# An embedding-sum kernel on one core: the engines' programs without a block, and a first load of 14 tiles in place of 16

### What does this kernel compute?

```
mask = (x > 0)                              # 1024 x 20000, from int32
ev = mask @ emb_w                           # 1024 x 16
rowsq = sum(emb_w * emb_w, axis=1)
second = 0.5 * (sum(ev * ev, axis=-1) - mask @ rowsq)
y = g_bias + mask @ bias_w + second[:, None]
```

### Which lines change?

The block is gone. Its four functions are plain functions now, which are called one after another at the end of `fm_kernel` with the engine as argument; each engine's instructions are written straight behind the barrier of line 238. The branches at the head and the closing barrier are no longer there.

The first x load carries 14 tiles instead of 16, with the remainder 58368 B a partition, and the load that held 12 tiles holds 14. The loads between them keep 16 tiles and begin two tiles earlier in x. The buffers keep their sizes and places.

```diff
-LOADS = [(c % SLOTS, 0, CHUNK) for c in range(8)] + [(2, 0, 12), (0, 0, 8), (1, 0, 4), (1, 4, 2), (1, 6, 1)]
+LOADS = [(0, 0, 14)] + [(c % SLOTS, 0, CHUNK) for c in range(1, 8)] + [(2, 0, 14), (0, 0, 8), (1, 0, 4), (1, 4, 2), (1, 6, 1)]
...
-        block = ctx.enter_context(nc.Block(no_gpsimd_drain=True))
-
...
-        @block.sync
-        def _(sp):
+        def sync_program(sp):
             sp.dma_start(scratch[:, 0:ROWS * COLS], w_all).then_inc(s_w, 16)
-            sp.dma_start(x_first[:, :], x_all[:, 0:QCOLS + CHUNK * BATCH]).then_inc(s_x[0], 16)
+            first = QCOLS + LOADS[0][2] * BATCH
+            sp.dma_start(x_first[:, 0:first], x_all[:, 0:first]).then_inc(s_x[0], 16)
...
-        @block.gpsimd
-        def _(pool):
+        def gpsimd_program(pool):
...
-        @block.vector
-        def _(dve):
+        def vector_program(dve):
...
-        @block.tensor
-        def _(pe):
+        def tensor_program(pe):
...
+        sync_program(nc.sync)
+        gpsimd_program(nc.gpsimd)
+        vector_program(nc.vector)
+        tensor_program(nc.tensor)
```

### What did one profiled run look like?

The page is one execution under the profiler, slowest core; times in us unless marked ns, Lnnn a source line. Parts: engine busy times, 40 slices in busy tenths (PEclk is TensorE's granted clock), DMA queues, the critical chain, the costliest instruction groups (busy, mean ns, idle before and its releaser), DMA issues.

```text
span 199.9 us, 2991 instructions
## 1 busy us (share of the span) xinstructions
PE 69.0 (34%) x1264; PEld 58.1 (29%) x1264; DVE 107.1 (54%) x93; POOL 0.4 (0%) x5
## 2 busy tenths in 40 slices
PE   0000137304710570067007600750175027337363
PEld 0000036204610460055006500640164026325253
DVE  0699379108900980197029602950494059267795
POOL 0000000000000000000000000000000000000000
DMA  6999999999999999999999999999999999999990
GB/s 217 484 426 426 426 459 459 446 420 472 472 420 420 420 420 420 420 420 420 420 420 498 446 408 472 472 420 433 420 420 420 420 452 393 413 420 436 408 390 26
DMA packets 2721, 83.31 MB, mean 417 GB/s; under 512 B 416, under 2 KB 672, under 8 KB 928
## 3 DMA queue, kind: packets, MB, share of 16 engines
q1 hardware_dynamic: 2720, 83.30, 96.9%
HBM read 83.30 MB, written 0.00 MB: 417 GB/s over the span
## 4 chain that ended last, share of the span: by engine, by line
DMA 82%; DVE 15%; PE 1%; SPq 1%; issue 0%
DMA x_ring<-x_all 82%; DVE masks L125 14%; PE acc L175 1%; SPq L91 0%; DVE sums L161 0%; SPq L90 0%; SPq L100 0%; DVE sums L166 0%; DVE y L168 0%
## 5 line engine op out<-in xcount | busy, mean ns | idle before, releaser
L175 PE MATMUL acc<-weights,masks 128*128 (+1 forms) x1240 | 67.6, 222 | 101.6 <-DVE masks L125 101.6
L175 PEld LDWEIGHTS acc<-weights,masks 128*128 128x128 bf16 x1240 | 57.1, 120 | 112.0 <-issue 111.5
L125 DVE TENSOR_SCALAR masks<-x_ring 128x2048 bf16<-128x2048 int32 (+1 forms) x50 | 57.4, 1214 | 56.4 <-DMA x_ring<-x_all 56.2
L125 DVE TENSOR_SCALAR masks<-x_first 128x2048 bf16<-128x2048 int32 x28 | 32.3, 1224 | 23.0 <-DMA x_first<-x_all 23.0
L186 PE MATMUL acc<-weights,ones 1*128 1x51 bf16 x8 | 0.5, 216 | 22.0 <-DVE weights L136 22.0
L186 PEld LDWEIGHTS acc<-weights,ones 1*128 1x128 bf16 x8 | 0.4, 113 | 22.0 <-DVE weights L136 22.0
L129 DVE TENSOR_TENSOR x_ring<-x_ring 128x2528 f32<-128x2528 f32 x1 | 2.8, 2793 | 6.7 <-DMA x_ring<-w_all 6.7
L134 DVE TENSOR_TENSOR x_ring<-x_ring,weights 128x2686 f32<-128x2686 f32 x1 | 3.0, 2957 | 0.0
L136 DVE TENSOR_TENSOR weights<-x_ring,weights 128x2686 bf16<-128x2686 f32 x1 | 3.0, 2957 | 0.0
L130 DVE TENSOR_REDUCE emb_sq<-x_ring 128x158 f32<-128x2528 f32 x1 | 2.8, 2786 | 0.0
L139 DVE TENSOR_SCALAR mask_rem<-x_first 128x256 bf16<-128x256 int32 x1 | 0.3, 293 | 4.5 <-DMA x_first<-x_all 4.5
(11 more groups left out here) (5 smaller groups left out, 0.6 us busy)
## 6 DMA issues: line engine op xcount, KB each, us to landing
x_first<-x_all SPq DMA_DIRECT2D x1, 8320.0 KB, 25.2
x_ring<-x_all SPq DMA_DIRECT2D x1, 6144.0 KB, 44.0
x_first<-x_all SPq DMA_DIRECT2D x1, 4096.0 KB, 34.3
x_ring<-x_all SPq DMA_DIRECT2D x1, 2048.0 KB, 19.9
x_ring<-w_all SPq DMA_DIRECT2D x1, 1343.0 KB, 5.9
x_ring<-x_all SPq DMA_DIRECT2D x1, 1024.0 KB, 22.0
x_ring<-x_all SPq DMA_DIRECT2D x1, 512.0 KB, 22.8
x_ring<-x_all SPq DMA_DIRECT2D x1, 256.0 KB, 23.0
```

The source lines that it names most:

```text
L125: return nc.vector.tensor_scalar(masks[m][:, cols], x, 0.0, None, ALU.is_gt)
L175: last = nc.tensor.matmul(acc[:, j, 0:PARTS * COLS], mask[:, j * P:(j + 1) * P], w, start=False, stop=stop)
```

### How fast was the old version?

| | us |
|---|---|
| median of three runs | 201.94 |
| the profiled execution | 201.7 |
| its span, from the first to the last instruction | 199.9 |
| busy: DVE | 107.1 |
| busy: PE | 69.0 |
| busy: PEld | 58.1 |

### What was expected?

The prediction took the DMA stream of x loads to bound the kernel. Branches 0.03, barrier 0.40, packets 0.05 and instruction packet 0 summed to 0.48 us less: 201.46 from the 201.94 us median, given as 201.4, range 200.9 to 202.1 us.

### Faster or slower?

Run time stayed within half a per cent, down by 0.47%.

The changed kernel takes 200.90 us, the median of six runs (200.78 to 200.98 us), against 201.91 us before, also six. The ratio is 0.9953, 95% interval 0.9942 to 0.9964: 0.95 us less, between 0.73 and 1.17 us. Forecast were 201.4 us, 0.48 us less by the sum. The direction is right and the time lies on the lower bound of the range, 200.9 us; the gain is twice the sum.

The account below looks back on a forecast made before the run.

Parts of the forecast that it names:

- The bound: Whole run: one long load stream on DMA queue q1, packets filling 96.9% of the time of 16 engines.
- The opening branches, 0.03 us: At the start: removing SP's branch ahead of the first load gains 0.03 us, between 0 and 0.07.
- The closing barrier, 0.40 us: At the end, behind the store of y: removing the barrier gains 0.40 us, between 0 and 0.44.
- the rival by which the time of the barrier isn't saved: At the end: the runtime's own closing wait absorbs the barrier's 0.40 us, leaving 201.9 us; chance 0.20.
- One packet a row, 0.05 us: First x load: one 58368 B packet a row instead of two of 33280 B gains 0.05 us, 0 to 0.10.
- The cover of the moved loads: At the 14-tile load: DVE is free 1.6 us before needed, so loads coming 2.4 us earlier cost nothing.
- The instruction packet, 0: In the stream: one q14 program packet still comes once, costing the same 0.35 us; 0 gained, 0.35 either way.
- one packet less: In the stream: the instruction packet disappears or falls on an engine ahead, 0.35 us more gained; within the 0.18 rival.
- more packets: In the stream: engines ending early fetch more instruction packets, 0.35 us each; three give 202.5 us; chance 0.10.
- the fourth part of the time: Outside the span: 1.8 us, listed beside the start, the stream of bytes and the tail.
- a rival with 0.18: More saved than the barrier: packet gone or harmless, or early engines do work outside the span; 201.1 us, chance 0.18.

Follow-up runs that it names:

- kernel with four added waits: Changed kernel, but POOL, DVE, ACT and PE also end with a wait for the store of y, without a barrier: 201.44 us, ratio 0.9983.

### Why the prediction came out as it did

*The bound.* Right: the stream of bytes. The steps between full loads are 19.35 us as before, and the 2.4 us by which the loads moved up changed nothing at the end.

*The opening branches, 0.03 us.* Nothing: 0.07 us of issue before and after, and SP's first DMA at 0.74 us in both.

*The closing barrier, 0.40 us.* Right in place and size. The span went from 199.9 to 199.5 us in the profiles; over the runs its mean went from 200.00 us (22 runs) to 199.55 us (6 runs), 0.45 us. The kernel with four added waits confirms it from the other side: the time outside the span is as with the block, and 0.36 us are gained. That refutes the rival by which the time of the barrier isn't saved.

*One packet a row, 0.05 us.* The count fell by 128 as forecast. From 8 to 22 us the packets are of 58368 B:

```profile
q1 hardware_dynamic: 104, 6.07, 100.1%
```

1.001 x 16 x 14 / 104 is 2.156 us each, at which rate the 66560 B of the old row would take 2.459 us against the 2.467 us of its two packets. That is some 8 ns a row, 0.06 us for the 8 rows of an engine, in keeping with the estimate. As time on the device it isn't shown: the loads alone gave no difference.

*The cover of the moved loads.* I costed the two tiles more in the ninth load at nothing for 1.6 us of slack; DVE waits 1.62 us there.

*The instruction packet, 0.* Right: one before, one after, with a step of 0.37 us where it was 0.35. Both rivals that rested on it, one packet less and more packets, did not come about. That an offset of a few instructions decides where the packet falls, as one of them had it, is not borne out: it didn't move in the kernels made to move it, nor when the block alone went. The Trainium skill's page "Runtime: NRT & Kernel Launch", section "Instruction fetch mechanics", calls such a refill mostly hidden. Here the long step stands beside the packet in every trace, 0.29 to 0.60 us over the step behind it. No run went without the packet, so that it makes the step long is argued from the two always coming together.

*What failed: the fourth part of the time, the 1.8 us outside the span.* I carried it over unchanged, and gave a smaller one only as half of a rival with 0.18, priced by the packet's 0.35 us. It shrank by 0.46 us. With the 0.45 us of the span that is 0.91 of the 0.95 us measured; the 0.08 us of the branch and the packets are not seen in it. The cause is the one that this rival named: a common closing barrier lets every engine end at the same moment, and without it four engines end before SP. The experiments show that this alone moves the time outside the span, and by which engine (POOL, then PE). That those engines then do work of their own beside SP fits them, but isn't shown, since no row of the trace lies there. Against this rival I had set only that the packets would not change, which was no argument against its other half. The rows that spoke for it were there: ACT stood at the barrier from 0.8 us and PE from 197.1 us, idle until 199.9 us. Of POOL, which sets the level, the trace of the kernel before shows the last work of its program and its part in the barrier nearly 199 us later:

```profile
0.74 0.20 POOL L112 MEMSET ones<- 1x128 bf16 x1 [0.29 <-POOLq L238]
```

```profile
L46 POOLq EVENT_SEMAPHORE  x2: 17/17/17, 199.7 to 199.8; - x2
```

That the time lies on the bound of the range is luck: 200.9 was made of the packet's 0.35 us and of upper ends for the branch, the packets a row and the medians, and none of these came about.

By the Trainium skill's page "Runtime: NRT & Kernel Launch", section "The ~15µs preamble/postamble breakdown", a barrier of all engines follows the kernel anyway. No run here shows a row of that part.

### What carries over to other kernels?

The barrier at the end of this program cost more than its own rows, 0.45 us in the span and as much again outside it: it held back engines that were done, and the run then took longer to close. Let each engine's program end where its work ends, let the engine that must wait for the last store wait alone, and try which one closes soonest; here SP alone gave 1.34 us outside the span, ACT by its own store 1.48 us, and POOL waiting beside SP 1.86 us. When a sum is made for a change at the end of a run, the time outside the span is one of its terms and wants bounds of its own.

### What did the runs show of the hardware that I had not expected?

What lies outside the span depends on which engine ends last: 0.52 us more with POOL than with SP alone, 0.25 us with PE, under 0.1 us with DVE, and the largest counts, not their sum.

One instruction packet of 0.01 MB, in a stream that fills the 16 DMA engines, goes with a step of a load that is 0.29 to 0.60 us longer, and it comes at the same place of the stream whether SP's program has 4 instructions more, DVE's 8 or PE's 16.
